# Graph network: one-hots of the second layer made in the first one's loop, index copy on ScalarE

### Which function is being tuned?

```python
# layer 1: 8 relations
x_transformed = jnp.einsum('ni,rio->rno', x, weight)
out = segment_sum(x_transformed[edge_type, dst], src) + bias
x = layernorm(x + out)
# layer 2
se = jnp.concatenate([x[src], edge_attr], axis=1)
h = relu(group_norm(se @ W1a + b1a, gn1a_w, gn1a_b))     # 256 wide
h = relu(group_norm(h @ W1b + b1b, gn1b_w, gn1b_b))      # 128 wide
agg = segment_sum(h, dst) / max(count, 1)
...                                                      # node network, 128 wide
x = layernorm(x + layer2)
```

### What was edited?

The one-hots and carry matrices of the second layer are made by VectorE in the first layer's loop, put in HBM (`k.hot`, 128 x 320 floats per group) and loaded in the second loop. There the square roots (`sd`) lie in PSUM, in the bank that a single-buffered `psM` leaves free. In the first loop the copy of the gather's indices (`y_idx`) is made by ScalarE, between the copies of the products, and VectorE reads the four accumulator columns of a group into registers at the head of a step. Four semaphores of the branch that does not run become one. The core of the diff:

```diff
@@ phase_edges0: sync_steps
                 if (q := at(KEEP)) is not None:
-                    store_products(sp, at_slot(slot, KEEP), q)
+                    s = at_slot(slot, KEEP)
+                    store_products(sp, s, q)
+                    if windowed:
+                        sp.wait_ge(hot_ready, (q + 1) * 2)
+                        sp.dma_start(k.hot[bass.ds(q, 1)].rearrange("a p m -> (a p) m"), hot[:, s, :]).then_inc(hot_stored[s], 16)
...
@@ phase_edges0: vector_steps
                 for slot, at in spans(dve, SUM):
+                    if (q := at(SUM)) is not None:
+                        firsts = [dve.value_load(k.src_first[0:1, bass.ds(q * QT + j, 1)], min_val=0, max_val=NODES) for j in range(QT)]
                     if (q := at(0)) is not None:
-                        if had(q, DEEP):
-                            dve.wait_ge(gathered[slot], uses(q - DEEP, slot, 16 * QT, DEEP))
-                        nc.vector.tensor_copy(y_idx[:, slot, :], k.y_rows[:, bass.ds(q * QT, QT)]).then_inc(y_ready, 1)
                         if had(q, DEEP):
                             dve.wait_ge(spans_ready, q - (DEEP - 1))
                         nc.vector.tensor_tensor(picks[:, slot], ..., ALU.is_equal).then_inc(picks_ready, 1)
+                        s = slot % RING
+                        if had(q, RING):
+                            dve.wait_ge(hot_stored[s], uses(q - RING, s, 16))
+                        nc.vector.tensor_tensor(hot[:, s, 0:QT * WIDTH].rearrange("p (j n) -> p j n", j=QT), k.iota[:, 0:WIDTH].unsqueeze(1).broadcast_to((P, QT, WIDTH)),
+                                                spread(k.rel[:, bass.ds(q * QT, QT)], P, WIDTH), ALU.is_equal).then_inc(hot_ready, 1)
+                        nc.vector.tensor_tensor(hot[:, s, QT * WIDTH:HOT].unsqueeze(1), k.apart[:].unsqueeze(1), spread(k.step[:, bass.ds(q, 1)], P, WIDTH),
+                                                ALU.is_equal).then_inc(hot_ready, 1)
                     if (q := at(SUM)) is not None:
                         dve.wait_ge(spans_ready, q + 1)
                         for j in range(QT):
-                            first = dve.value_load(k.src_first[0:1, bass.ds(q * QT + j, 1)], min_val=0, max_val=NODES)
                             if had(q, 1) or j > 0:
                                 dve.wait_ge(added_up, q * QT + j)
-                            span = k.acc[:, bass.ds(first, SPAN)]
+                            span = k.acc[:, bass.ds(firsts[j], SPAN)]
...
@@ phase_edges0: scalar_steps
+            if windowed:
+                for slot, at in spans(act, 0):
+                    q = at(0)
+                    if had(q, DEEP):
+                        act.wait_ge(gathered[slot], uses(q - DEEP, slot, 16 * QT, DEEP))
+                    nc.scalar.copy(y_idx[:, slot, :], k.y_rows[:, bass.ds(q * QT, QT)]).then_inc(y_ready, 1)
+                    keep_products(act, slot % RING, q)
+                return
             for slot, at in quads(act, 0):
                 keep_products(act, slot, at(0))
-            if windowed:
-                return
...
@@ phase_edges1
-        sd, rs = (sb(f"e1_{n}", [P, RING, 2, QT * G], FP32) for n in ("sd", "rs"))
-        near = sb("e1_near", [P, RING, QT, WIDTH], FP32)
-        moved = sb("e1_moved", [P, RING, WIDTH], FP32)
+        rs = sb("e1_rs", [P, RING, 2, QT * G], FP32)
+        hot = sb("e1_hot", [P, DEEP, HOT], FP32)
...
-        psT, psB, psM = ..., pb("e1_psM", [P, RING, QT * C])
+        psT, psB, psM = ..., pb("e1_psM", [P, QT * C])
+        sd = pb("e1_sd", [P, RING, 2, BANK // (2 * RING)])[:, :, :, 0:QT * G]
...
@@ phase_edges1: sync_steps
+                if (q := at(HOTS)) is not None and windowed:
+                    s = at_slot(slot, HOTS, DEEP)
+                    if had(q, DEEP):
+                        sp.wait_ge(S["sum"], q - (DEEP - 1))
+                    sp.dma_start(hot[:, s, :], k.hot[bass.ds(q, 1)].rearrange("a p m -> (a p) m")).then_inc(hot_in[s], 16)
...
@@ phase_edges1: tensor_steps
-                    pe.wait_ge(S["eq"], q + 1)
-                    if had(q, RING):
-                        pe.wait_ge(S["out"], q - 1)
+                    if had(q, 1):
+                        pe.wait_ge(S["out"], q)
                     if windowed:
+                        of = at_slot(slot, MERGE, DEEP)
+                        pe.wait_ge(hot_in[of], uses(q, of, 16, DEEP))
                         carried = had(q, 1)
                         for j in range(QT):
-                            last = nc.tensor.matmul(psM[0:WIDTH, s, 0:SW], near[:, s, j, :], h[:, s, j, :], start=j == 0,
+                            last = nc.tensor.matmul(psM[0:WIDTH, 0:SW], hot[:, of, j * WIDTH:(j + 1) * WIDTH], h[:, s, j, :], start=j == 0,
                                                     stop=j == QT - 1 and not carried)
                         if carried:
-                            pe.wait_ge(S["moved"], q)
-                            pe.wait_ge(S["out"], q)
-                            last = nc.tensor.matmul(psM[0:WIDTH, s, 0:SW], moved[:, s, :], window_sums[:, 1 - s, :], start=False, stop=True)
+                            last = nc.tensor.matmul(psM[0:WIDTH, 0:SW], hot[:, of, QT * WIDTH:HOT], window_sums[:, 1 - s, :], start=False, stop=True)
...
@@ phase_edges1: vector_steps
-                    if windowed:
-                        nc.vector.tensor_tensor(near[:, s], k.iota[:, 0:WIDTH].unsqueeze(1).broadcast_to((P, QT, WIDTH)),
-                                                spread(k.rel[:, bass.ds(q * QT, QT)], P, WIDTH), ALU.is_equal).then_inc(S["eq"], 1)
-                        if had(q, 1):
-                            nc.vector.tensor_scalar(moved[:, s, :], k.apart[:], k.step[:, bass.ds(q, 1)], None, ALU.is_equal).then_inc(S["moved"], 1)
...
+    k.hot = nc.dram_tensor("hot", (Q, P, HOT), FP32, kind="Internal").ap()
```

More of the change, by code:

```diff
@@ L55 @@
 WIDTH = 64
+HOT = (QT + 1) * WIDTH
 W = T * P // WINDOW
@@ L486, in compare_keys, with first_of_key @@
     last.then_inc(s, 1)
[L489 to L497, removed]
+def first_of_key(nc, dve, q, lower, eq, before, key_f, key_trash, dup, mixed, idx, found):
+    nc.vector.tensor_tensor(before, eq, lower.unsqueeze(1).broadcast_to((P, QT, P)), ALU.mult).then_inc(found, 1)
+    dve.wait_ge(found, q * 4 + 1)
+    nc.vector.tensor_reduce(dup, before, AX.X, ALU.max).then_inc(found, 1)
+    dve.wait_ge(found, q * 4 + 2)
+    nc.vector.tensor_tensor(mixed, dup, key_trash[:, bass.ds(q * QT, QT)], ALU.mult).then_inc(found, 1)
+    dve.wait_ge(found, q * 4 + 3)
+    nc.vector.tensor_tensor(idx, mixed, key_f[:, bass.ds(q * QT, QT)], ALU.add).then_inc(found, 1)
 def either(k, eng, steps):
@@ L527, in phase_edges0 @@
         ea = sb("e0_ea", [P, RING, QE], FP32)
+        hot = sb("e0_hot", [P, RING, HOT], FP32)
         edge_a = sb("e0_edge_a", [P, RING, QT * H], FP32)
@@ L533, in phase_edges0 @@
         y_ready, picks_ready, spans_ready, added_up = sem("e0_y_idx_ready"), sem("e0_picks"), sem("e0_spans"), sem("e0_added_up")
-        eq_ready, before_ready, dup_ready, mixed_ready, idx_ready, sum_ready, out_ready = (
-            sem(f"e0_{n}") for n in ("eq_ready", "before", "dup", "mixed", "idx_ready", "sum_ready", "out_ready"))
+        eq_ready, found, sum_ready, out_ready = (
+            sem(f"e0_{n}") for n in ("eq_ready", "found", "sum_ready", "out_ready"))
         gathered = [sem(f"e0_gathered{i}") for i in range(DEEP)]
@@ L543, in phase_edges0 @@
         a_ready, a_kept = sem("e0_a_ready"), sem("e0_a_kept")
+        hot_ready, hot_stored = sem("e0_hot_ready"), [sem(f"e0_hot_stored{i}") for i in range(RING)]
         a_stored = [sem(f"e0_a_stored{i}") for i in range(RING)]
@@ L580, in sync_steps @@
                 if (q := at(KEEP)) is not None:
-                    store_products(sp, at_slot(slot, KEEP), q)
+                    s = at_slot(slot, KEEP)
[3 more added lines that the diff above has]
+                        sp.dma_start(k.hot[bass.ds(q, 1)].rearrange("a p m -> (a p) m"), hot[:, s, :]).then_inc(hot_stored[s], 16)
             products_stored(sp)
             if windowed:
+                for slot in range(RING):
+                    sp.wait_ge(hot_stored[slot], 16 * (Q // RING))
                 return
@@ L624, in gpsimd_steps @@
                     pool.wait_ge(out_ready, q + 1)
-                    pool.wait_ge(idx_ready, q + 1)
+                    pool.wait_ge(found, (q + 1) * 4)
                     for j in range(QT):
@@ L671, in vector_steps @@
                     first_of_key(nc, dve, q, k.lower[:], eq[:, s], before[:], k.src_f, k.src_trash, dup[:], mixed[:],
-                                 idx[:, s, :], before_ready, dup_ready, mixed_ready, idx_ready)
+                                 idx[:, s, :], found)
         def tensor_steps(pe, windowed):
@@ L896, in phase_edges1 @@
     LOAD, GATHER, ADD, SQ_A, GN_A, TURN, B, GN_B, RELU_B, BACK, EQ, MERGE, SCATTER = 0, 1, 3, 4, 5, 6, 7, 8, 9, 10, 10, 11, 12
-    KEYS = 8
```

(45 more changed lines are left out.)

### Where does the old version spend its time?

One profiled execution on the slowest core, in us unless ns is written; L12 is line 12 of the kernel. 1 busy time (PEld: TensorE's weight loads), 2 busy tenths in 40 slices (PEclk: granted clock), 3 DMA queues, 4 the chain that ended last, 5 costly groups with the idle time before them and its releaser, 6 DMA issues. The chain is left out here.

```text
span 5547.5 us, 107449 instructions
## 1 busy us (share of the span) xinstructions
PE 4448.9 (80%) x26805; PEld 3684.5 (66%) x26805; DVE 3951.9 (71%) x6553; ACT 2676.8 (48%) x4458; POOL 3560.0 (64%) x3354
## 2 busy tenths in 40 slices
PE   6747667777667766666669999999999999999788
PEld 2326556666566655555468888888888888888655
DVE  8834444444444444445689999999999999999555
ACT  3411111111111111112168888888888888888422
POOL 2017777777777777773077777777777777777200
PEclk8868998888988899997689999999999999999899
DMA  5556666666666666665466666666666666666322
GB/s 191 186 209 197 203 200 200 198 197 199 202 196 202 198 201 199 201 197 167 170 192 191 189 188 189 188 188 189 188 190 189 188 188 189 188 189 191 94 97 90
DMA packets 458546, 1027.54 MB, mean 185 GB/s; under 512 B 147316, under 2 KB 188152, under 8 KB 456952
## 3 DMA queue, kind: packets, MB, share of 16 engines
q1 hardware_dynamic: 323352, 686.42, 36.8%
q0 software_dynamic: 133120, 327.37, 20.3%
q10 hardware_dynamic: 2016, 13.08, 0.6%
HBM read 698.08 MB, written 328.41 MB: 185 GB/s over the span
## 5 line engine op out<-in xcount | busy, mean ns | idle before, releaser
L983 POOL DMA_INDIRECT e_xa<-xa_table,e_xa_idx x1664 | 1881.2, 1131 | 724.6 <-issue 497.6
L608 POOL DMA_INDIRECT e_vals<-y_table,e_y_idx x1664 | 1647.1, 990 | 591.1 <-issue 470.8
L652 DVE TENSOR_TENSOR acc<-e_ps_span,acc 128x192 f32 x1664 | 595.7, 358 | 1180.2 <-DVE acc L652 613.4
L570 ACT COPY e_edge_a<-e_ps_a 128x1024 f32<-128x1024 f32 x416 | 420.9, 1012 | 1827.0 <-PE e_ps_a L563 1827.0
L684 PE MATMUL e_ps_span<-e_picks,e_vals 128*128 128x192 f32 x3328 | 747.2, 375 | 638.4 <-DMA e_vals<-y_table,e_y_idx 471.8
L684 PEld LDWEIGHTS e_ps_span<-e_picks,e_vals 128*128 128x128 f32 x3328 | 631.0, 217 | 770.0 <-DVE acc L652 751.7
L563 PE MATMUL e_ps_a<-w1a_e,e_ea 128*128 128x256 f32 x3328 | 871.4, 409 | 72.7 <-DMA e_ea<-in_ea_T 72.7
L563 PEld LDWEIGHTS e_ps_a<-w1a_e,e_ea 128*128 128x128 f32 x3328 | 693.1, 212 | 162.1 <-DMA e_ea<-in_ea_T 71.9
L1023 PE MATMUL e_psB<-w1b_c,e_hT 128*128 128x128 f32 x3328 | 686.8, 288 | 0.0
L1024 PE MATMUL e_psB<-w1b_c,e_hT 128*128 128x128 f32 x3328 | 644.2, 275 | 0.0
L1067 ACT ACTIVATE e_hT<-e_psT,gn1a 128x512 f32<-128x512 f32 x832 | 633.2, 761 | 3.6 <-PE e_psT L998 3.5
(11 more groups left out here) (185 smaller groups left out, 5650.7 us busy)
## 6 DMA issues: line engine op xcount, KB each, us to landing
edge_a<-e_edge_a SPq DMA_DIRECT2D x416, 512.0 KB
e_edge_a<-edge_a SPq DMA_DIRECT2D x416, 512.0 KB
e_ea<-in_ea_T SPq DMA_DIRECT2D x416, 256.0 KB
y_table<-t_y SPq DMA_DIRECT2D x98, 512.0 KB, 2.8
e_vals<-y_table,e_y_idx POOLq DMA_INDIRECT x1664
e_xa<-xa_table,e_xa_idx POOLq DMA_INDIRECT x1664
sums<-e_window_sums SPq DMA_DIRECT2D x416, 32.2 KB
n_sums<-sums SPq DMA_DIRECT2D x28, 451.5 KB, 4.0
```

Source lines behind the costliest of these rows:

```text
L608: nc.gpsimd.indirect_dma_start(vals[:, slot, j, :], None, k.y.rearrange("n (r c) -> (n r) c", r=R), bass.IndirectOffsetOnAxis(ap=y_idx[:, ...
L652: nc.vector.tensor_tensor(span, ps_span[:, at_slot(slot, SUM), j, 0:SPAN], span, ALU.add).then_inc(added_up, 1)
L983: nc.gpsimd.indirect_dma_start(xa[:, s, j, :], None, k.xa, bass.IndirectOffsetOnAxis(ap=xa_idx[:, s, j:j + 1], axis=0)).then_inc(gathered[ ...
```

### How long did it take before?

| | |
|---|---|
| time, median of 3 (range) | 5544.1 us (5540.98 to 5560.26) |
| profiled execution: its own time, span | 5549.31 us, 5547.5 us |
| busy share of the span: PE, DVE, ACT, POOL | 80%, 71%, 48%, 64% |
| first layer's loop, 400 to 2500 us: PE, DVE, ACT, POOL busy of 2100 us | 1471.82, 964.05, 404.82, 1577.82 us |
| the same stretch: gathers on POOL, granted clock, DMA share | 1593, 0.91, 0.62 |
| second layer's loop, 2750 to 5200 us: PE, DVE, ACT, POOL busy of 2450 us | 2306.30, 2385.24, 2007.47, 1881.16 us |
| the same stretch: gathers on POOL, granted clock, DMA share | 1664, 0.99, 0.60 |

### Did it help?

The kernel now needs 16.5% more time.

| | before | changed |
|---|---|---|
| median (range) | 5552.18 us (5540.98 to 5565.02, 4 runs) | 6465.52 us (6458.31 to 6470.99, 4 runs) |
| ratio, 95% interval | | 1.1646 [1.163, 1.1662] |
| profiled execution, span | 5547.5 us | 6456.6 us |
| first loop, per group of 512 edges | 5.27 us (1593 gathers in 2100 us) | 7.73 us (1500 gathers in 2900 us) |
| second loop, per group | 5.74 us (2100 us / 366) | 5.44 us (2000 us / 367.5) |

Four gathers are a group and a loop has 416, so the first loop lost (7.73 - 5.27) x 416 = 1023 us and the second gained (5.74 - 5.44) x 416 = 125 us; 1023 - 125 = 898 of the 913 us.

The account below looks back on a forecast made before the run. The prediction took the first loop as near GpSimd's pace, then bound by waits shared by two groups, and the second as passing from VectorE to TensorE: 5544 + 595 - 105 = about 6034 us; predicted 6030, range 5780 to 6230.

Parts of the forecast that it names:

- The chain of waits: First loop: index copy q follows product copy q-1, hence gather q-2 landed; GpSimd starts about 3.7 us later.
- The ring's length: First loop: two groups share one loop of waits of 13.4 us, 6.7 per group against 5.27 before.
- landing to the end of the product copy: First loop: from gather landed, through TensorE's span and attribute products, to ScalarE's product copy done; 4.2 us per two groups.
- index copy and hand-over: First loop: ScalarE's index copy and passing it to GpSimd, 0.5 us of the 13.4 us per two groups.
- four gathers: First loop: GpSimd's gathers of one group, 4.7 us of the 13.4 us per two groups.
- TensorE's products at their old durations: First loop: span and attribute products timed from the kernel before, inside the 4.2 us from landing to product copy end.
- The landing time: First loop: GpSimd's end of group q-2 to TensorE's span product, read as 4.3 us; 4.0 us in the sum.
- the forecast of a clear slowdown: Whole program: slower given 0.87, same 0.02, faster 0.11; about 6030 us predicted.
- VectorE then has slack: First loop: register loads moved ahead and new compares lie on VectorE, which has slack; no time charged.
- The second loop: VectorE gives up 0.50 us per group, TensorE takes over near 5.49 against 5.74; about 105 us gained.
- The sum: Whole program: 5544 + 595 lost in the first loop - 105 gained in the second = about 6034 us.
- The way to the other side: First loop: early landings, ScalarE's copies never hold GpSimd up; 5.0 us per group, total about 5330; faster given 0.11.

### Why the direction was right, in part by luck, and the size wrong

The main cause of the slowdown is the place of the index copy in ScalarE's order, which closes a ring through TensorE, and the low clock at which TensorE then runs in that ring. With the copy alone moved to ScalarE in the kernel before, the program took 6502 us against 5542, and the first loop 7.57 us per group against 5.27 (7.73 with the whole change). Moving the copy one place forward on ScalarE, ahead of the product copy of the group before, gave 5943 us, as much as putting it back on VectorE (5935): the order costs the time, not the engine. With the copy left in its late place and filler products that kept TensorE's clock up, the program took 5809 us, less than in either of these: at the full clock the ring no longer set the pace.

- **The chain of waits, right.** The prediction said that the index copy of group q would follow the product copy of q-1, hence gather q-2, that two groups would share such a ring, and that GpSimd would stand idle about 3.7 us. It stood idle 4.66 us in the turn read (722.2 us / 142 = 5.1 on average), once in two groups.
- **The ring's length, too short.** It said 13.4 us per two groups, 6.7 each; measured 7.73 each. Term by term, in the turn read (15.86 us): landing to the end of the product copy 4.2 said, 6.80 measured; index copy and hand-over 0.5 said, 1.07 measured; four gathers 4.7 said, 5.20 measured; landing 4.0 said, 2.79 measured (from the last gather's end at 2021.60 to the next span product at 2024.39).
- **The failed step: TensorE's products at their old durations.** The 4.2 us from landing to the end of the product copy held the span and the attribute product at 1.46 and 1.89 us, read in a group of the kernel before at a granted clock of 1.00. The ring leaves TensorE idle some 7 us per turn, and the granted clock in the busy stretch behind that idle time was 0.56, close to the lower of its two levels (1.2 of 2.4 GHz), against 1.00 a few us later. The two products then took 2.92 and 3.04 us (2.86 and 2.68 on average over the turns): the wait lengthens the work that follows it, and so the ring. With six filler products per group, and the copy and loads left as in the change, the clock was 0.99 and the program took 5809 us, 657 less. The Trainium skill, "TensorE: Matmul & The Clock Gate", section "HAM oscillation — how this bites in real kernels", describes bursts that each start at half clock after a wait for a DMA; this trace agrees (2.92 against 1.46 us for the same products).
- **The landing time, misread, and with it luck.** The prediction took the gather at 1504.35, whose row names the index copy as releaser, for the first of a group, and so found 4.3 us to landing. Counted from the start, the gather at 1499.35 is the 851st, third of group 212 (the first group is 0); the fourth ended at 1501.55, and the span product that waited for them began at 1503.36, 1.8 us later. The first gather of group 214 is the one at 1507.02. GpSimd had an index copy in hand all the time: its idle 0.31 us was the same 0.30 us as between any two gathers, so no wait.

```profile
1500.61 0.94 POOL L608 DMA_INDIRECT e_vals<-y_table,e_y_idx  x1 [0.30 <-issue]
1501.85 0.94 POOL L608 DMA_INDIRECT e_vals<-y_table,e_y_idx  x1 [0.30 <-issue]
...
1507.02 0.95 POOL L608 DMA_INDIRECT e_vals<-y_table,e_y_idx  x1 [0.30 <-issue]
```

With 1.8 us for the landing, the prediction's own sum is 4.2 + 0.5 + 4.7 + 1.8 = 11.2 us per two groups, 5.6 each, and 5544 + 137 - 105 = about 5576 us in all; with the 2.2 us that a landing took on average over that loop (800 to 2400 us) it is about 5660 us. Either is only 1 or 2% above the time before. GpSimd would have started some 1.1 us late (1507.59 + 0.5 - 1507.02), not 3.7. So at the old durations the ring alone did not carry the forecast. The misreading put some 2 us too much into a turn, and in the run the low clock put in about as much (2.86 + 2.68 against 1.46 + 1.89 us); that the forecast of a clear slowdown came true, and that 3.7 lay near 4.66, was in that part luck.

- **"VectorE then has slack", wrong.** The prediction put the register loads and the new compares at nothing. Read in a row ahead of the step, the four loads cost VectorE 3.06 us per group in which it does nothing; between the sums they were partly hidden, a load and a sum together taking 0.85 us (starts at 1501.66 and 1502.50) against 0.46 for a sum without its load (1.82 us for four). The first two rows are from the kernel before, the last from the run with the copy back on VectorE and the loads read ahead:

```profile
1501.66 0.36 DVE L652 TENSOR_TENSOR acc<-e_ps_span,acc 128x192 f32 x1 [0.49 <-DVE acc L652]
1502.50 0.36 DVE L652 TENSOR_TENSOR acc<-e_ps_span,acc 128x192 f32 x1 [0.49 <-DVE acc L652]
...
1500.84 1.82 DVE L669 TENSOR_TENSOR acc<-e_ps_span,acc 128x192 f32 x4
```

In the kernel before, the loads alone gave 5823 us. And the matrices had two buffers, each held until its store, itself queued behind the product store, had landed: with copy and loads both undone the program still took 5801 us, and 5477 us with four buffers.

- **The losses do not add up.** Alone, the copy costs 961 us and the loads 284 us, and the two buffers 323 us (5801 - 5477). That is 1568 us; all three together cost the first loop 1023 us. Waits that run side by side overlap.
- **The second loop, right.** The prediction said that VectorE gives up 0.50 us per group but TensorE takes over near 5.49; measured 5.44 with TensorE busy in 2000.00 of 2000 us, a gain of 125 us against 105 said.
- **The sum.** 5544 + 595 - 105 was said; 1023 in place of 595 makes nearly all of the difference, and the time passed the upper end of the range, 6230. The way to the other side (the copies on ScalarE never hold GpSimd up, about 5330 us) did not come about: GpSimd was held up 142 times in 286 groups.

### What carries over to other kernels?

Moving a tiny instruction to an idle engine puts it behind everything that engine waits for: write down what stands ahead of it in program order, follow that back until it comes round to its own result, and count how many groups are in that ring. When the ring leaves TensorE idle for several microseconds, work out its products at the clock the trace shows after such waits, not at their old durations. When a change moves several things, price each of them, also those that look free: here two more losses, register loads in a row and buffers that wait for their store, stood behind the first. A releaser printed on an idle time that all neighbours have too is no wait: count instructions from the start before naming the group a row belongs to.

### What was not expected of the hardware?

- Four register loads in a row left VectorE idle for 3.06 us (853.4 us / 279), about 0.77 us each; between the sums, a load and a sum took 0.85 us together, and a sum without a load 0.46.
- GpSimd began a gather 0.97 us after the end of the index copy it had been idle for (2015.43 to 2016.40), while gathers in a row stand 0.30 us apart.
- With the roots read from PSUM, the second loop's reciprocal took 556 ns against 540 from SBUF, and the gather beside it was still long, 1.41 us against 0.95 for its neighbours (1.47 in the kernel before). TensorE was busy throughout, so neither held the loop.
